# The last stage of a decoder megakernel: two of eight token groups sent densely through all eight experts of the second mixture

**Trace summary.** The page is one execution under the profiler, slowest core; times in us unless marked ns, Lnnn a source line. Parts: engine busy times, 40 slices in busy tenths (PEclk is TensorE's granted clock), DMA queues, the critical chain, the costliest instruction groups (busy, mean ns, idle before and its releaser), DMA issues. The chain is left out here.

```text
span 2256.6 us, 76545 instructions
## 1 busy us (share of the span) xinstructions
PE 1805.4 (80%) x33032; PEld 1292.3 (57%) x33033; DVE 1482.0 (66%) x3248; ACT 1076.9 (48%) x2132; POOL 732.0 (32%) x824
## 2 busy tenths in 40 slices
PE   6999999998689372688889888889887777556674
PEld 4667767766557230365666555656565567545553
DVE  4777777776543768486867777786968344775444
ACT  3656666565233361456565556556554514312222
POOL 0111111111057500445343535353525110206773
PEclk9999999999589695799999999999998865557986
DMA  5000000000211111000000000000000030001114
GB/s 192 11 3 11 11 12 7 2 2 3 89 37 51 45 58 42 6 4 12 9 12 18 3 17 4 18 3 8 8 3 8 3 114 5 14 25 43 52 51 134
DMA packets 43092, 65.03 MB, mean 29 GB/s; under 512 B 6824, under 2 KB 27824, under 8 KB 41992
## 3 DMA queue, kind: packets, MB, share of 16 engines
q1 hardware_dynamic: 35720, 45.70, 6.2%
q0 software_dynamic: 7040, 14.43, 2.2%
HBM read 41.27 MB, written 18.84 MB: 27 GB/s over the span
## 5 line engine op out<-in xcount | busy, mean ns | idle before, releaser
L2822 POOL TENSOR_TENSOR delta_scaled_beta_k<-delta_scaled_beta_k,delta_decays 128x256 f32<-128x256 f32 x160 | 141.8, 908 | 256.7 <-PE bank L2359 256.7
L2942 DVE COPY_PREDICATED delta_neg_a_and_p_t<-delta_level_int,bank 128x512 f32<-128x512 uint8 x192 | 163.8, 921 | 28.9 <-PE bank L2359 19.4
L2359 PE MATMUL bank<-weights_sb,delta_scaled_beta_k 64*64 64x64 f32 x6144 | 122.8, 229 | 73.7 <-POOL delta_scaled_beta_k L2822 43.9
L721 POOL TENSOR_TENSOR attn_probs<-attn_probs,attn_row_sum 128x512 f32<-128x512 f32 x64 | 65.4, 1042 | 343.7 <-DVE attn_row_sum L809 343.7
L2359 PEld LDWEIGHTS bank<-weights_sb,delta_scaled_beta_k 64*64 64x64 f32 x6144 | 110.3, 143 | 96.8 <-issue 96.1
L2979 DVE STREAM_TRANSPOSE delta_inverse_t<-delta_inverse 64x512 f32<-64x512 f32 (+1 forms) x192 | 135.4, 705 | 20.7 <-ACT delta_inverse L2599 18.9
L2593 ACT ACTIVATE delta_two_less_ax<-bank 128x512 f32<-128x512 f32 x160 | 86.3, 597 | 96.2 <-PE bank L2380 95.0
L300 PE MATMUL bank<-attn_z_self_t,weights_sb 128*128 128x256 f32 x512 | 126.4, 386 | 6.7 <-ACT attn_cross_keys L591 3.0
L309 PE MATMUL bank<-attn_w_value_out,attn_z_self_t 128*64 128x512 f32 x512 | 124.3, 606 | 3.0 <-DVE x_all L768 2.7
L617 ACT ACTIVATE attn_probs_t<-bank 128x512 f32<-128x512 f32 x128 | 69.9, 595 | 116.5 <-PE bank L412 116.5
L2599 ACT ACTIVATE delta_inverse<-bank 128x512 f32<-128x512 f32 x128 | 69.3, 595 | 92.7 <-PE bank L2390 92.6
(11 more groups left out here) (548 smaller groups left out, 4647.8 us busy)
## 6 DMA issues: line engine op xcount, KB each, us to landing
weights_sb<-in_w_moe_dram SPq DMA_DIRECT2D x1, 4352.0 KB, 15.8
z_rows<-moe_z_all SPq DMA_DIRECT2D x16, 256.0 KB, 2.8
weights_sb<-moe_outs SPq DMA_DIRECT2D x8, 512.0 KB, 7.1
weights_sb<-in_w_delta_dram SPq DMA_DIRECT2D x1, 2816.0 KB, 11.5
weights_sb<-in_ctx_tok_dram SPq DMA_DIRECT2D x8, 264.0 KB, 5.2
attn_x_channels<-in_x_dram SPq DMA_DIRECT2D x8, 256.0 KB, 3.0
weights_sb<-in_w_self_dram SPq DMA_DIRECT2D x2, 1024.0 KB, 8.9
attn_ctx_channels<-in_ctxT_dram SPq DMA_DIRECT2D x8, 256.0 KB, 2.6
```

Of the source, the lines that this page charges most:

```text
L2359: last = pe.matmul(two[eo][rows(sg), u], kr[r, hp, t], second(kq[r, g % 2, :, hp, t], c), start=first, stop=True, skip_group_check=True)
L2822: pool.tensor_tensor(r_[:, :, 0, :], r_[:, :, 0, :], a_[:, :, 1, 0:1].to_broadcast([128, T // (2 * c), c]), ALU.mult)\
L2942: last = dve.copy_predicated(second(AP[:, eo, hps(P), :, :, :].rearrange("p h b i n -> p (h b i) n"), c), m_, two[eo][:, :].rearrange("p ( ...
```

**Starting point.**

| | us |
|---|---|
| median of the runs | 2263.87 (2258.01 to 2267.24) |
| profiled execution, its own time | 2258.45 |
| its span | 2256.6 |
| PE busy / PEld | 1805.4 / 1292.3 |
| DVE / ACT / POOL busy | 1482.0 / 1076.9 / 732.0 |
| mean granted clock of PE | 0.874 of full |

**Task.**

```python
z = layernorm(x, ln_g, ln_b)                 # of layernorm(x)
probs = softmax(z @ rW + rb)                 # 8 experts
topv, topi = top_k(probs, 2)
mask = sum(one_hot(topi, 8) * topv[..., None], -2)
w = mask / max(sum(mask, -1), 1e-8)
hid = gelu(einsum('bth,ehf->btef', z, W1) + b1)      # f = 256
outs = einsum('btef,efh->bteh', hid, W2) + b2
return x + sum(outs * w[..., None], 2)
```

**Patch.** Groups 0 and 1 (8 tiles, ND = 2) are no longer sorted. Each goes through all eight experts: 16 units u = (group, expert) of 512 tokens. A unit is cut into four pieces for PE: up product of hidden half 0, of half 1 (W1 stationary, 512 tokens moving), then the down product of two tiles, and of the other two, each for the unit before: `pieces(a, b)` runs pieces a to b-1, and piece k = 4u + q stands for up of unit u (q = 0, 1) or down of unit u-1 (q = 2, 3). ACT applies the Gelu to 128x512 with b1 as its per-partition bias, DVE adds the unit's result times the token's weight for this expert (zero if not chosen) to x. The results of the first four units (HELD) are copied by ACT to SBUF and added later. Pieces 0 to 19 stand between the list work on PE and ACT, the rest are spread over the loop's first 52 iterations. A dense group is transposed by PE into the output within the loop, together with the b2 term, and stored by SP.

Groups 2 to 7 stay sorted: NS = 24 tiles, TL = (2*24*128 + 8*127)//128 = 55, six list chunks. The sorted path changes too: W1 of the tile is loaded from DRAM by SP into a ring of four and is the stationary operand, so the hidden layer comes out transposed; b1 is the Gelu's bias, addressed by a register; the addition of b1, the two hidden transposes and their copy go, as do the diagonals and rows of b1. The two reciprocal deviations are computed in one pass over [128, 2, 32]. Gain and offset on z move from DVE to ACT, and so do the normalised rows and the scaling of x of the dense groups. The dense tokens' choice of experts on DVE stands behind the lists and the row numbers. The way back has six groups of two 256 KB loads.

```diff
@@ sync
+                    sp.wait_ge(s["experts"], 1)
+                    for t in range(TL):
+                        e = sp.value_load(expert[0:1, t:t + 1], min_val=0, max_val=E - 1)
+                        if t >= W_RING:
+                            sp.wait_ge(s["up"], t - W_RING + 1)
+                        sp.dma_start(w1s[:, t % W_RING, :], w_moe1[:, bass.ds(e, 1), 0:F1].rearrange("p o f -> p (o f)"))\
+                            .then_inc(w1_in[t % W_RING], 16)
...
-                    for c in range(NT // 8):
-                        k = slice(8 * c, 8 * c + 8)
+                    for c in range(NG - ND):
+                        k = slice(4 * c, 4 * c + 4)
@@ tensor
+                    def dense_up(u, c):
+                        g, e = divmod(u, E)
+                        if u >= 1:
+                            pe.wait_ge(s["dense_hidden"], 2 * (u - 1) + c + 1)
+                        pe.matmul(bank[4 + c][:, :], wF[:, e, c * 128:(c + 1) * 128], zTd[:, g, :], start=True, stop=True)\
+                            .then_inc(s["dense_up"], 1)
+                    def dense_down(u, half):
...
+                            if 1 <= u <= HELD:
+                                pe.wait_ge(s["dense_read"], u)
+                            elif u > HELD:
+                                pe.wait_ge(s["dense_mixed"], u)
+                        for i in (2 * half, 2 * half + 1):
+                            t = slice(i * 128, (i + 1) * 128)
+                            for c in range(2):
+                                last = pe.matmul(bank[3][:, t], hd[:, u % 2, c, t], wF[:, e, F1 + c * 128:F1 + (c + 1) * 128], start=c == 0,
+                                                 stop=c == 1, skip_group_check=True)
...
+                    for n in range(NG):
+                        if n + 1 < NG:
+                            to_z_t(n + 1)
+                        logits(n)
+                    pe.wait_ge(moe1_loaded, 16)
+                    pieces(0, 4)
                     pe.wait_ge(s["one_hot"], 1)
...
+                    pieces(4, 8)
+                    for c in range(CHUNKS):
+                        pe.wait_ge(s["placed"], c + 1)
+                        pe.wait_ge(s["placed_low"], c + 1)
+                        for k in range(8):
...
+                        pieces(8 + 2 * c, 10 + 2 * c)
...
-                    for t in range(3):
+                    for t in range(2):
                         fetch(t)
                         to_z_sorted_t(t)
-                        if t >= 1:
-                            up(t - 1)
+                    up(0)
                     for t in range(TL):
-                        if t + 3 < TL:
-                            fetch(t + 3)
-                            to_z_sorted_t(t + 3)
                         if t + 2 < TL:
-                            up(t + 2)
-                        hidden_t(t)
-                        if t >= 1:
-                            down(t - 1)
+                            fetch(t + 2)
+                            to_z_sorted_t(t + 2)
+                        pieces(first_piece(t), (first_piece(t) + first_piece(t + 1)) // 2)
+                        if t + 1 < TL:
+                            up(t + 1)
+                        pieces((first_piece(t) + first_piece(t + 1)) // 2, first_piece(t + 1))
+                        down(t)
@@ scalar
+                    pieces(0, 8)
+                    for c in range(CHUNKS):
                         act.wait_ge(s["in_tile"], c + 1)
                         act.activation(at_tile[:, c % 2, :, 1, :], in_tile[:, c % 2, :, :], ACT.Copy, scale=ids[:, 0:1])\
                             .then_inc(s["placed_low"], 1)
+                        if c >= 1:
+                            pieces(6 + 2 * c, 8 + 2 * c)
...
+                        for c in range(2):
+                            last = act.activation(h[:, t % 2, c, :], bank[1 + 6 * (t % 2)][:, c * 128:c * 128 + 128], ACT.Gelu, bias=sm[:, bass.ds(e * 2 + (B1_AT + c), 1)])
@@ vector
+                    def dense_mixed(u):
...
+                        y_ = held[:, u, :] if u < HELD else bank[3][:, :]
...
+                        for i in range(4):
+                            last = dve.scalar_tensor_tensor(x_all[:, 4 * g + i, :], y_[:, i * 128:(i + 1) * 128], wd[:, 4 * g + i, e:e + 1],
+                                                            x_all[:, 4 * g + i, :], ALU.mult, ALU.add)
...
                     for t in range(TL):
-                        if t + 3 < TL:
-                            fetch(t + 3)
-                            zs_t(t + 3)
                         if t + 2 < TL:
-                            pre_gelu(t + 2)
-                        if t < NT:
-                            x_scaled(t)
-                        if t >= 1:
-                            out_rows(t - 1)
+                            fetch(t + 2)
+                            zs_t(t + 2)
+                        if t < 2:
+                            for u in range(HELD // 2 * t, HELD // 2 * (t + 1)):
+                                dense_mixed(u)
+                        for u in range(max(HELD, first_piece(t) // 4 - 1), first_piece(t + 1) // 4 - 1):
+                            dense_mixed(u)
+                        if t < NS:
+                            x_scaled(D0 + t)
+                        out_rows(t)
```

More of the change, by code:

```diff
@@ new lines, in dense_w_t, with dense_x_t @@
+                    def dense_w_t(g):
+                        pe.wait_ge(s["dense_mixed"], E * (g + 1))
+                        for i in range(4):
+                            last = pe.transpose(bank[3][0:E, i * 128:(i + 1) * 128], wd[:, 4 * g + i, :], IDENT)
+                        last.then_inc(s["w_t_ps"], 1)
+                    def dense_x_t(g):
+                        pe.wait_ge(s["w_t"], g + 1)
+                        pe.wait_ge(s["constants"], 2)
+                        for i in range(4):
+                            pe.matmul(bank[3][:, i * 128:(i + 1) * 128], x_all[:, 4 * g + i, :], IDENT, start=i == 0, stop=False,
+                                      skip_group_check=True)
+                        pe.matmul(bank[3][:, :], b2p[:, :], wT[:, :], start=False, stop=True, skip_group_check=True).then_inc(s["x_t_ps"], 1)
@@ new lines, in _ @@
+                    for n in range(NG - ND):
+                        z_t(n)
+                    z_dense(0)
+                    act.wait_ge(s["shifted"], 1)
+                    act.activation(sparse[0][:, :, :], sparse[0][:, :, :], ACT.Exp).then_inc(s["exp"], 1)
+                    for g in range(ND):
+                        z_t(NG - ND + g)
+                        if g + 1 < ND:
+                            z_dense(g + 1)
+                    act.wait_ge(s["shifted"], 2)
+                    act.activation(dense[0][:, :, :], dense[0][:, :, :], ACT.Exp).then_inc(s["exp"], 1)
@@ L1678, in _ @@
[L1678 to L1679 removed]
+                    dve.wait_ge(s["logits"], NG)
+                    shifted(dense[0], dense[1], bank[3][:, 0:D0 * E], D0)
+                    link(two_weights(sparse[1], sparse[2], wts, NS))
                     dve.wait_ge(s["counts"], 1)
[L1682 removed]
+                    tot = bank[1][:, 0:E * NS]
```

531 lines of the change are left out of this document (299 added, 232 removed).

**Effect.** Faster: a run takes 3.3% less time than it did.

The changed kernel took 2192.35 us (median of 4 runs, 2185.30 to 2194.58) against 2265.55 us of the kernel before on the same chip (2258.01 to 2270.53): ratio 0.9674, 95% interval 0.9639 to 0.9710, so 73 us faster at the medians. The two profiled executions differ by 67.15 us (2191.3 against 2258.45). Forecast were -64.8 us and 2199 us; the result lies inside the range. Up to 1963.2 us both traces are busy alike, to under 3 us on every engine (TensorE 1626.7 and 1624.1 us, clock 0.90 in both), and the last stage begins at 1963.33 and 1963.25 us; so the difference between the profiles is in the last stage.

The account below looks back on a forecast made before the run. GpSimd's indirect transfer count was taken to bound the loop, 181.5 of 188.2 us. Front -14.5, loop -44.1 and way back -6.2 sum to -64.8, so 2263.87 becomes 2199 us, range 2188 to 2224.

Parts of the forecast that it names:

- Front: Last stage up to the first gather: it comes about 2023.4 us against 2037.93, -14.5 us.
- Steps (a) to (e): Front: joint deviations, fewer TensorE groups before logits, smaller selection, later counts, shorter way to lists; first chunk 2001.2 us.
- six lists of 1.2 us: Lists before the first gather: TensorE's list groups, part of 15.9 us at full clock with three up pairs, two downs.
- The allowance of 1 us for half clock: Lists before the first gather: 1 us added for stretches in which TensorE runs at half clock.
- Rival 2: Lists stay at half clock: 10.5 us of dense work doubles, less the 1 allowed; 2208 us, chance 0.12.
- Loop: Sorted tiles: 110 indirect transfers at 1.278 us plus waits, 144.1 us against 188.2, -44.1 us.
- my 3.5: Loop: scatters' waits for finished rows fall from 6.6 to 3.5 us, chosen between 0 and 6.6.
- The first mixture's window: Earlier loop of fp32 tiles, TensorE busy 20.00 of 20.00 us at clock 1.00; taken as nearest, so nearly full clock.
- Rival 1: TensorE becomes the loop's bound, 3.0 us per tile, 166 us for 55 tiles; 2221 us, chance 0.13.
- Rival 3: GpSimd's transfers get slower, through the SBUF interface shared with VectorE: +11.5 us, 2210 us, chance 0.07.
- Rival 4: Half clock through lists and loop with TensorE's idle time kept: loop 235 us, 2298 us, slower than before, chance 0.03.
- Way back: After the loop: six groups of products instead of eight, -4.4, and a shorter first return wait, -1.8: -6.2 us.

Follow-up runs that it names:

- before_exp_first: Kernel before with ScalarE's routing exponential put ahead of its bias-row copies; front 68.29 us against 74.57, median 2262.21 us, ratio 0.9989 to before.
- late_x: Changed kernel with ScalarE's eight scalings of x for the dense groups moved behind its list work; front 58.32 us, median 2199.79 us, ratio 0.9717 to before.
- nd1: Changed kernel with one dense group instead of two, 126 indirect transfers; loop 164.87 us, median 2224.76 us, ratio 0.9831 to before.
- no_dense_in_loop: Changed kernel without the loop's 12 dense units, dense output after the loop; loop 143.57 us, median 2199.87 us, ratio 0.9716 to before.
- double_w1: Changed kernel loading 256 KB instead of 128 KB of weights per sorted tile, second half unread; loop 143.87 us, median 2198.95 us, ratio 0.9704 to before.
- nd3: Changed kernel with three dense groups instead of two, 47 sorted tiles; loop 136.57 us, median 2191.38 us, ratio 0.9681 to before.
- nd2_held6: Changed kernel, two dense groups, with six held units instead of four; loop 146.57 us, median 2194.88 us, ratio 0.9704 to before.
- nd3_held6: Changed kernel with three dense groups and six held units, added two per iteration; loop 133.27 us, median 2179.34 us, ratio 0.9635 to before.
- late_mix: Changed kernel with the held units' additions one per iteration in iterations 1 to 4; loop 143.17 us, median 2193.66 us, ratio 0.9691 to before.
- nd3_best: nd3_held6 with late_x's edit and three filling products before the first list; front 52.97, loop 137.07 us, median 2176.79 us, ratio 0.9639 to before.
- late_x_fill: late_x with four unread TensorE products filling the wait before the first list; front 56.38 us, median 2189.50 us, ratio 0.9678 to before.

**Why the prediction was right.**

**Front, -14.5 forecast, -17.4 measured** (57.15 against 74.57). Steps (a) to (e) came true one after the other, the first on time and the rest growing late: normalised rows at 1966.39 (forecast 1966.4), exponential done at 1986.65 (1986.1), one-hots done at 1993.8 (1992.4), VectorE's first chunk at 2002.88 (2001.2), first list operand of ScalarE at 2005.85 (2004). Two causes are seen: ScalarE's dense rows hold up the last transposes (0.78 and 1.54 us in the chain at 1979.74, I allowed 0.4), and the selection took 7.1 us (1986.65 to 1993.77) where I gave 6.3: a reduction of 192 elements took 0.63 us, no less than the 0.60 of 256 (L1660 in the run before_exp_first). before_exp_first shows that the exponential's place was worth 6.3 us by itself; it tests no other part of the front, so what the joint deviations, the work taken off TensorE and the shorter lists are worth one by one is read from the chains and not from runs.

**The step that was mis-sized is the list groups**: "six lists of 1.2 us". In the profile of before the lists ran in a stretch of clock 0.50, and I carried that price into a sum that I had declared to be at full clock. They measured 0.56 us for the first and 0.40 between up and down groups at clock 1.00, 2.6 us for six and not 7.2, so 4.6 us less. The allowance of 1 us for half clock was not needed behind 2005.85, and the sum itself was 0.3 too high (2004 + 15.9 + 2.2 + 1 is 2023.1 and not 2023.4). Against these 5.9 us stand 1.9 for the late start, 0.8 from ScalarE's operand to the first list group, which the sum left out, and 0.3 for the up and down groups. What is left is the 2.9 us by which the front came out shorter; that errors of up to 4.6 us ended so near is partly luck. That the part would be TensorE's, with five groups of 1.78 or 1.85 us, was right: 11.6 us from the first list (2006.65) to the last (2018.27), of which six lists are 2.6 us, three up pairs 5.3 and two downs 3.7.

**Rival 2 (lists at half clock)** was wrong for this order of work, but late_x shows how near it lay: the same products after one wait of 4.54 us had the half clock in their first 5 us. In the changed kernel the last up pair ahead of the lists still took 3.20 us, and the clock was full when they began.

**Loop, -44.1 forecast, -44.4 measured.** 110 x 1.278 = 140.6, and 3.0 us of waits (5.4 in eight waits, less eight times 0.30 of issue) against my 3.5. The price and the count were worked out; the 3.5 was a choice between 0 and 6.6, and that it came so close is luck. nd1 confirms the price from the other side (1.32 us per transfer added, 1.278 and the waits that come with it). no_dense_in_loop and double_w1 show that what I costed at nothing (dense units, doubled bytes of weight loads) is nothing. The first mixture's window was the right row for the clock: 0.96 in the loop. TensorE was busy for 111.9 us where I had 103; 5 us of that are the dense groups' own output, which I had left out, and it cost nothing in a loop with that much room.

**Rival 1 (TensorE bounds the loop)** is false at two groups and true at three; the point lies between 112 us of TensorE's busy time in 143.8 (after) and 128 us in 136.6 (nd3). **Rival 3 (slower GpSimd)** cost next to nothing: gathers took 940 to 1082 ns, as in the earlier trace rows to the nanosecond. Its mechanism shows all the same, in one scatter. Of VectorE's 64 new products 48 read a bank, and the 16 for the held units have both tensors in SBUF. The scatter that was issued beside eight of these took 1172 ns (the longest of the 71 before took 998):

```profile
2031.38 2.40 DVE L1890 SCALAR_TENSOR_TENSOR x_all<-moe_dense_held,moe_dense_w,x_all 128x128 f32<-128x128 f32 x8
...
2031.42 1.17 POOL L1463 DMA_INDIRECT moe_outs<-moe_out_rows,moe_put_row  x1 [2.47 <-DVE moe_out_rows L1908]
```

Every scatter of 1.17 or 1.18 us in the fourteen traces, twelve in ten of them, started beside such a block of eight (nd2_held6 and nd3_held6 have two each); no scatter without one took over 1.11 us, and in late_mix, where the blocks are of four, the longest took 1.04. So these products lengthen a scatter beside them by 0.18 us, which a loop of 110 transfers doesn't feel.

**Rival 4 (half clock everywhere)** didn't occur. Its mechanism is real, though: the loop's clock was 0.82 with 52.8 us of TensorE's time spent idle before the transposes (nd1), 0.96 with 30.1 us (after), 0.99 with 5.5 us (nd3). The Trainium skill (TensorE: Matmul & The Clock Gate, HAM oscillation) says that waits for DMA between groups of matmuls send the clock back to half. The order of the three loops agrees. But a loop that still waits for gathers need not keep the half-clock price, as the prediction had it by that rule: in the changed kernel's loop the waits for gathers were short, 26.9 us in 24 waits or 1.1 us each, and the clock stayed at 0.96. Behind the wait of 4.54 us for VectorE in late_x and that of 2.49 us for ScalarE in nd3_best it was at half, and there no DMA was waited for.

**Way back, -6.2 forecast, -5.2 measured.** Six groups at 2.2 us are the -4.4. Of the first return's wait I had taken 1.8 off, and the first group does come 1.9 us earlier behind the last scatter (5.5 us for 7.4, at 2169.68); but VectorE then waits 1.0 us for the second pair of loads, which lands at 2173.0, so 0.8 remain.

**Sum:** -17.4 - 44.4 - 5.2 = -67.0 against -64.8. The medians differ by 73 us, 6 us more, because the profiled execution of before lay 7.1 us below its median and that of after 1.1 us; no step of the change explains these 6 us. The forecast of 2199 us, 7 above the measured median, carries that difference. That both profiled executions began the stage at the same time (1963.3 us), where others lie up to 8 us later or 5 us earlier, is luck too.

**What to carry to other kernels.**

Find the engine whose count of fixed-price instructions fills a loop, and pay for fewer of them with time of an engine that idles there; what the swap brings is count times pitch, until the paying engine is full, and beyond that point the same edit can change its sign (two more units ahead of the first tile: 2.8 us longer with two groups, 3.3 us shorter with three). Before carrying a duration of TensorE into a sum, look at the granted clock of the stretch it comes from. Starting products earlier can lose time if TensorE then has a long wait for another engine: here it came back at half clock from waits of 4.54 and 2.49 us, and at full clock from one of 1.10 us.

**What the runs showed that was not expected.**

The last stage starts anywhere between 1958.1 and 1971.4 us in fourteen profiled executions of fourteen programs whose code ahead of it is the same; in five traces compared by windows all is alike up to 500 us and nearly so up to 900, and most of the spread arises between 900 and 1960 us. Its cause stays open. It is larger than most single edits here, so that the ratios put nd1, the changed kernel and nd3_held6 in the order of their stages, but not the changed kernel and nd3 (0.9674 and 0.9681, with stages of 226.2 and 216.0 us).

Filling an idle stretch of TensorE with products that nobody reads made the real work after it faster (the first list group and up pair 0.57 and 1.94 us for 0.92 and 3.74; the front 1.94 us shorter, late_x_fill against late_x). And a gather's landing grew from 2.6 to 3.2 us at twice the weight bytes without any effect on a loop that looks two tiles ahead.
